# V's products added into the second layer's seven block products, from rows scaled by GpSimd

## What was changed

In the first two pairs V is computed as before, each row tile's block one product earlier. From the third pair on, V has no matmuls of its own. GpSimd multiplies the transposed normalized rows (`xs`) by the row factors, written as f16 quarters (`xvq`), and forms three sums and two differences of the quarters (`xvs` and in place); VectorE has formed the corresponding sums of the V weights once (`wv_sums`, with `wv` now f16). Each of the seven products then ends with four more matmuls over these. The row factors reach all partitions through HBM: ScalarE's queue stores `rr` transposed (`rrd`), and SyncE loads rows of it, broadcast. Four output tiles go round in place of five. The order of the products changes, and `h` is laid out so that a pair's part is contiguous; the second layer's input is loaded by pairs (512 KB transfers) and no longer by groups (1024 KB).

```diff
@@ -66,6 +66,8 @@
 
     hs_h = nc.dram_tensor("hs", [(NG - 1) * 512, 4096], F16, kind="Internal")
     w2d_h = nc.dram_tensor("w2d", [FF, D], FP8, kind="Internal")
+
+    rrd_h = nc.dram_tensor("rrd", [NT, 128], F32, kind="Internal")
 
     ctx = ExitStack()
 
...
@@ -138,11 +140,17 @@
     xnb = r2[:, 4096:6144].bitcast(BF16)
...
-    xo = [w2s[:, 8192:12288].bitcast(F32), w2s[:, 12288:16384].bitcast(F32), xnt[:, 10240:12288].bitcast(F32),
-          r2[:, 2048:3072], r2[:, 3072:4096]]
+    xo = [w2s[:, 8192:12288].bitcast(F32), w2s[:, 12288:16384].bitcast(F32), r2[:, 2048:3072], r2[:, 3072:4096]]
...
+    wvk = [(r3[:, 0:2048].bitcast(F16), 0, 4), (r2[:, 8192:9216].bitcast(F16), 4, 2), (xnt16[:, 8192:10240], 6, 2)]
...
+    wvx = [w2s[:, 0:4096].bitcast(F16), w2s[:, 4096:8192].bitcast(F16), xnt16[:, 10240:12288]]
+
+
+    xvb = [w1s[:, 16384 + o * 8192:24576 + o * 8192] for o in range(2)]
+    xvq = [t[:, 0:4096].bitcast(F16).rearrange("p (j i c) -> p j i c", j=NJ, i=2) for t in xvb]
+    xvs = [[t[:, 4096 + s * 1024:5120 + s * 1024].bitcast(F16).rearrange("p (j c) -> p j c", j=4) for s in range(3)] for t in xvb]
+    xvr = [t[:, 7168:8192].bitcast(F32) for t in xvb]
 
     wbk = r3[:, 0:1024]
     junk = r3[:, 1024:1536].bitcast(BF16)
...
@@ -382,23 +394,19 @@
         return w2x[:, s * 8192:(s + 1) * 8192].rearrange("p (f c) -> p f c", f=16)
 
 
-    def h2(i, v):
-        if i % 2 == 1:
-            t = w1s[:, v * 8192:(v + 1) * 8192].bitcast(F16)
-        elif v < 3:
-            t = r1h[:, v * 4096:(v + 1) * 4096]
-        elif i == 0:
-            t = xnt16[:, 0:4096]
-        else:
-            t = w2s[:, 0:8192].bitcast(F16)
-        return t.rearrange("p (k t c) -> p k t c", k=2, t=4)
-
-    def hl_count(i):
-        return 64 * ((i + 1) // 2)
+    def h6(t):
+        return t.rearrange("p (a k t i c) -> p a k t i c", a=2, k=2, t=4, i=2)
+
+
+    def h2(P, v):
+        if P < 2:
+            return h6(hc(NG - 1, v))[:, P]
+        t = w1s[:, v * 4096:(v + 1) * 4096].bitcast(F16) if P % 2 == 0 else r1h[:, v * 2048:(v + 1) * 2048]
+        return t.rearrange("p (k t i c) -> p k t i c", k=2, t=4, i=2)
 
 
     def adds(m):
-        return 12 * (m // 7) + (2, 4, 6, 8, 9, 10, 12)[m % 7]
+        return 12 * (m // 7) + (2, 4, 5, 6, 8, 10, 12)[m % 7]
 
 
     OBANK = (6, 0, 1, 2, 3, 7)
...
@@ -470,12 +478,17 @@
 
 
         def load_xo(k):
-            sp.dma_start(xo[k % 5], x_rows(row_tile(k))).then_inc(d_xo[k % 5], 16)
+            sp.dma_start(xo[k % 4], x_rows(row_tile(k))).then_inc(d_xo[k % 4], 16)
 
         def load_xv(i):
-            s = (i + 1) % 2
-            sp.dma_start(xnt[:, s * 4096:(s + 1) * 4096], xs_h.ap()[order2[i] * 128:(order2[i] + 1) * 128, :]
-                         ).then_inc(d_xv[s], 16)
+            sp.dma_start(xnt[:, 4096:8192], xs_h.ap()[order2[i] * 128:(order2[i] + 1) * 128, :]).then_inc(d_xv, 16)
+
+        def load_rr(P):
+
+            for k in (2 * P + 1, 2 * P):
+                q = row_tile(k)
+                sp.dma_start(xvr[P % 2][:, 128 * (1 - k % 2):128 * (2 - k % 2)], rrd_h.ap()[q:q + 1, :].to_broadcast([128, 128])
+                             ).then_inc(d_rr[P % 2], 16)
 
         sp.wait_ge(d_xs, 16 * NG)
         sp.wait_ge(pe_w, NR)
...
@@ -483,35 +496,39 @@
         load_xo(1)
         sp.wait_ge(pe_x, NR)
         load_xv(0)
-        sp.wait_ge(pe_y, NR)
+        sp.wait_ge(a_g, 4 * NR)
         load_xo(2)
-        sp.wait_ge(a_g, 4 * NR)
         load_xo(3)
-        load_xo(4)
         sp.dma_start(bvb, bv_h.ap().to_broadcast([128, D])).then_inc(d_bb, 16)
         sp.dma_start(b2b, b2_h.ap().to_broadcast([128, D])).then_inc(d_bb, 16)
+        sp.wait_ge(pe_y, NR)
+        sp.wait_ge(d_rs, 16)
+        load_rr(2)
+        load_rr(3)
+        sp.wait_ge(pe_v, 4)
+        load_xv(1)
         for k in range(NT):
             q = row_tile(k)
-            if k == 3:
-
-                sp.wait_ge(pe_o, 14)
-                load_xv(1)
+            P = k // 2
+            if k % 4 == 0 and 4 <= k and k // 4 + 1 < NG:
+
+                sp.wait_ge(p_xv, 7 * (P + 1 - 1))
+                load_xv(k // 4 + 1)
             if k < 2:
 
                 sp.wait_ge(v_b0, k + 1)
             else:
 
-                sp.wait_ge(v_o, 12 * (k // 2) + 9 + 3 * (k % 2))
-            sp.dma_start(out_h.ap()[q * 128:(q + 1) * 128, :], xo[k % 5]).then_inc(d_out[k % 5], 16)
-            if k % 4 == 3 and k // 4 + 2 < NG:
-
-                sp.wait_ge(pe_v, k + 1)
-                load_xv(k // 4 + 2)
-            if k + 5 < NT:
-                sp.wait_ge(d_out[k % 5], 16 * (k // 5 + 1))
-                load_xo(k + 5)
...
 
 
     def pool_prog(gp):
...
@@ -585,9 +602,29 @@
 
         gp.wait_ge(d_bb, 32)
         gp.wait_ge(v_hx, 5)
+        def xv(P):
+
+            b, a = P % 2, P % 2
+            gp.wait_ge(d_rr[b], 32 * (P // 2))
+            gp.wait_ge(d_xv, 16 * (P // 2 + 1))
+            if P >= 4:
+
+                gp.wait_ge(pe_o, 7 * (P - 1))
+            slot = xnt[:, 4096:8192].rearrange("p (j i a c) -> p j i a c", j=NJ, i=2, a=2)[:, :, :, a, :]
+            r = xvr[b].rearrange("p (i c) -> p i c", i=2).unsqueeze(1).to_broadcast([128, 4, 2, 128])
+            for j in (0, 4):
+                gp.tensor_tensor(xvq[b][:, j:j + 4], slot[:, j:j + 4], r, ALU.mult).then_inc(p_xv, 1)
+            gp.wait_ge(p_xv, 7 * (P - 2) + 2)
+            a11, a12, a21, a22 = (xvq[b][:, 4 * k:4 * k + 4, i, :] for i in range(2) for k in range(2))
+            for out, y, z, op in ((xvs[b][1], a21, a22, ALU.add), (xvs[b][0], a11, a22, ALU.add), (xvs[b][2], a11, a12, ALU.add),
+                                  (a21, a21, a11, ALU.subtract), (a12, a12, a22, ALU.subtract)):
+                gp.tensor_tensor(out, y, z, op).then_inc(p_xv, 1)
+
         for k in range(2, NT):
-            gp.wait_ge(d_xo[k % 5], 16 * (k // 5 + 1))
-            gp.tensor_tensor(xo[k % 5], xo[k % 5], b2b, ALU.add).then_inc(p_add, 1)
+            gp.wait_ge(d_xo[k % 4], 16 * (k // 4 + 1))
+            gp.tensor_tensor(xo[k % 4], xo[k % 4], b2b, ALU.add).then_inc(p_add, 1)
+            if k % 2 == 1 and k >= 5:
+                xv(k // 2)
 
 
     def vector_prog(v):
...
...
         def hsums(P, n):
 
-            i, r = P // 2, P % 2 * 128
-            if i == 0:
+            if P < 2:
                 v.wait_ge(a_g, 4 * NR)
             else:
-                v.wait_ge(d_hl[i % 2], hl_count(i))
+                v.wait_ge(d_hl[P % 2], 64 * (P // 2))
             for u in range(4):
-                t = h2(i, u)
-                a11, a12, a21, a22 = (t[:, k, :, j * 256 + r:j * 256 + r + 128] for j in range(2) for k in range(2))
+                t = h2(P, u)
+                a11, a12, a21, a22 = (t[:, k, :, i, :] for i in range(2) for k in range(2))
                 hs = [x[:, u * 512:(u + 1) * 512].rearrange("p (t c) -> p t c", t=4) for x in hxs[P % 2]]
                 out, x, y, op = ((hs[1], a21, a22, ALU.add), (hs[0], a11, a22, ALU.add), (a21, a21, a11, ALU.subtract),
                                  (a12, a12, a22, ALU.subtract), (hs[2], a11, a12, ALU.add))[(0, 1, 2, 4, 3)[n]]
...
@@ -832,6 +868,22 @@
                 if u < 3:
                     own.mark(k)
             k.then_inc(v_hx, 1)
+
+
+        def wv_sums(which):
+            v.wait_ge(d_wv, 16 * NJ)
+            v.wait_ge(pe_y, NR)
+            for j in (0, 2):
+                def quarter(k, c):
+                    t, j0, n = wvk[0 if k == 0 else 1 + j // 2]
+                    o = 4 * k + j - j0
+                    return t.rearrange("p (j c) -> p j c", j=n)[:, o:o + 2, c * 512:(c + 1) * 512]
+
+                b11, b12, b21, b22 = (quarter(k, c) for k in range(2) for c in range(2))
+                x = [t.rearrange("p (j c) -> p j c", j=4)[:, j:j + 2, :] for t in wvx]
+                for out, y, z, op in ((x[0], b11, b12, ALU.add), (x[1], b21, b22, ALU.add), (x[2], b11, b22, ALU.add),
+                                      (b12, b12, b22, ALU.subtract), (b21, b21, b11, ALU.subtract))[which]:
+                    v.tensor_tensor(out, y, z, op).then_inc(v_wx, 1)
 
         for n in range(5):
             hsums(0, n)
...
@@ -846,28 +898,34 @@
             take(P, 0, 1, k1, 0)
             if more:
                 hsums(P + 1, 0)
+            if P < 2:
+                attention(k0, 2)
+                v.wait_ge(v_v, k0 + 1)
             take(P, 1, 2, k1, 1)
             take(P, 1, 3, k0, 1)
             if more:
                 hsums(P + 1, 1)
-            take(P, 2, 4, k0, 0, False, 1)
-            take(P, 2, 5, k0, 1, True, 4)
-            attention(k0, 6)
+            if P < 2:
+                attention(k1, 4)
+                v.wait_ge(v_v, k1 + 1)
+            if P == 1:
+                wv_sums(slice(3, 5))
+            take(P, 2, 4, k0, 1, False, 4)
             if more:
                 hsums(P + 1, 2)
-            take(P, 3, 6, k1, 0, False, 2)
-            v.wait_ge(v_v, k0 + 1)
-            take(P, 3, 7, k0, 1)
```

(171 more changed lines are left out.)

## The computation

```python
Q = xn @ Wq + bq;  K = xn @ Wk + bk;  V = xn @ Wv + bv
S_ = jnp.tril(jnp.einsum('bqd,bkd->bqk', Q, K)) / jnp.sqrt(1024)
A  = softmax(S_, axis=2)                       # masked scores count as 0, not as -inf
attn = jnp.einsum('bqk,bql->bql', A, V)        # = (row sum of A) * V: 'k' is summed over A alone
h  = gelu(xn @ ternary(W1).T + b1)             # ternary: entries -1, 0, 1; W1 is (4096, 1024)
ffn = h @ ternary(W2).T + b2                   # W2 is (1024, 4096)
out = X + attn + ffn
```

## The kernel as it stood

| | us |
|---|---|
| median of the runs (2574.74 to 2885.87) | 2622.06 |
| the profiled execution's time | 2574.93 |
| its span, slowest core (8 cores: 2563.9 to 2573.4) | 2573.4 |
| TensorE matmuls busy | 2536.9 (99%) |
| VectorE busy | 1796.5 (70%) |
| ScalarE busy | 940.1 (37%) |
| GpSimd busy | 467.5 (18%) |
| chain that ended last, L1227 (the seven products) | 29% |
| chain, L1155 (first layer) | 28% |
| chain, L1208 (V) | 8% |

### Its profile

One profiled execution on the slowest core, in us unless ns is written; L12 is line 12 of the kernel. 1 busy time (PEld: TensorE's weight loads), 2 busy tenths in 40 slices (PEclk: granted clock), 3 DMA queues, 4 the chain that ended last, 5 costly groups with the idle time before them and its releaser, 6 DMA issues.

```text
span 2573.4 us, 42935 instructions; the slowest of 8 cores (2563.9 to 2573.4 us)
## 1 busy us (share of the span) xinstructions
PE 2536.9 (99%) x15708; PEld 1503.6 (58%) x15708; DVE 1796.5 (70%) x2540; ACT 940.1 (37%) x1708; POOL 467.5 (18%) x349
## 2 busy tenths in 40 slices
PE   7999999999999999999999999999999999999999
PEld 3444445454444888888888885444444444444444
DVE  4655776678678777777777777866666666666664
ACT  3677666555444666666666662000000000000000
POOL 0011110001120664511221211111111111111110
PEclk9999999999999999999999999999999999999999
DMA  9566774343333422222322324544444444444441
GB/s 293 147 206 201 237 200 149 129 130 123 109 121 117 140 110 105 115 99 114 118 99 99 132 75 139 188 155 147 148 147 148 147 148 147 155 155 148 148 147 41
DMA packets 85613, 365.28 MB, mean 142 GB/s; under 512 B 9072, under 2 KB 17792, under 8 KB 64160
## 3 DMA queue, kind: packets, MB, share of 16 engines
q1 hardware_dynamic: 54336, 224.02, 24.4%
q0 software_dynamic: 21280, 73.50, 10.0%
q10 hardware_dynamic: 9792, 65.02, 7.5%
HBM read 247.16 MB, written 117.44 MB: 142 GB/s over the span
## 4 chain that ended last, share of the span: by engine, by line
PE 96%; DVE 1%; DMA 1%; issue 1%; ACT 0%; SPq 0%; DVEq 0%; ACTq 0%
PE ps L1227 29%; PE ps L1155 28%; PE ps L1065 18%; PE ps L1052 9%; PE ps L1208 8%; PE ps L1148 2%; PE ps L1032 1%; DMA xnt<-wkt 1%; PE ps L1100 1%; DVE xnt L831 0%; SPq L421 0%; ACT xnt L923 0%; PE ps L1069 0%; DVE r L831 0%; SPq L423 0%
## 5 line engine op out<-in xcount | busy, mean ns | idle before, releaser
L1065 PE MATMUL ps<-xnt,r 128*128 128x512 bf16 (+3 forms) x2304 | 471.0, 361 | 0.0
L1155 PE MATMUL ps<-xnt,w1s 128*128 128x256 f16 x3840 | 458.4, 273 | 0.0
L1155 PEld LDWEIGHTS ps<-xnt,w1s 128*128 128x128 fp8e4 x3840 | 375.7, 98 | 43.5
L1155 PE MATMUL ps<-xnt,w2s 128*128 128x256 bf16 (+1 forms) x2880 | 353.6, 273 | 0.0
L1065 PEld LDWEIGHTS ps<-xnt,r 128*128 128x128 bf16 x2304 | 216.9, 98 | 221.9
L997 ACT ACTIVATE r<-r,b1l 128x512 f16<-128x512 f32 x472 | 301.2, 719 | 0.0
L1155 PEld LDWEIGHTS ps<-xnt,w2s 128*128 128x128 fp8e4 x2880 | 281.8, 98 | 32.8
L632 DVE TENSOR_REDUCE r<-ps 128x1 f32<-128x512 f32 (+3 forms) x288 | 183.7, 644 | 167.1 <-PE ps L1065 163.6
L777 DVE TENSOR_TENSOR r<-ps,xnt 128x1024 f32<-128x1024 f32 x120 | 146.9, 1224 | 156.5 <-PE ps L1155 156.5
L900 ACT ACTIVATE ps<-ps,r 128x512 f32<-128x512 f32 (+3 forms) x288 | 180.1, 625 | 184.0 <-DVE r L632 182.5
L1052 PE MATMUL ps<-xnt,r 128*128 128x512 bf16 x1024 | 227.5, 383 | 6.3 <-ACT xnt L923 6.3
(11 more groups left out here) (133 smaller groups left out, 3052.2 us busy)
## 6 DMA issues: line engine op xcount, KB each, us to landing
hs<-r SPq DMA_DIRECT2D x60, 1024.0 KB, 3.9
r<-x SPq DMA_DIRECT2D x86, 512.0 KB, 7.0
w1s<-hs ACTq DMA_DIRECT2D x32, 1024.0 KB, 14.5
xnt<-xs SPq DMA_DIRECT2D x30, 1024.0 KB, 9.4
r<-hs ACTq DMA_DIRECT2D x21, 1024.0 KB, 11.4
w2s<-w1t POOLq DMA_DIRECT2D x32, 512.0 KB, 8.2
xs<-xnt SPq DMA_DIRECT2D x16, 1024.0 KB, 5.6
w2s<-w2t POOLq DMA_DIRECT2D x32, 512.0 KB, 5.6
```

The lines of the kernel that those rows point to most:

```text
L1065: m = t.matmul(b, qt[:, o:o + 128], xnt[:, c * 4096 + j * 512:c * 4096 + j * 512 + w], start=j == 0, stop=j == NJ - 1)
L1155: k = t.matmul(bank(b)[:, h * 256:(h + 1) * 256], w[:, j, f * 128:(f + 1) * 128], x[:, j, :], start=j == 0, stop=j == 3)
```

## Timing with the edit

New time over old: 1.0045, so close to no change.

The changed kernel is slower by 0.45%: the ratio to the kernel before is 1.0045, 95% interval 1.0033 to 1.0057, 11.6 us on 2575 us. Its median was 2587.58 us, that of the kernel before in the same series 2598.61 us. (The medians of both kernels hold executions in which one die ran at a lower clock, whatever the kernel; the ratios leave these out.) Timed again on another chip the ratio was 1.0058, interval 1.0041 to 1.0075.

A forecast was written before the change was run, and what follows sets the result against it. The prediction took TensorE alone to set the pace in the last stage. From 2574.7 us it took 25.8 us of matmuls and added 13 us (8 stall, 3 third pair, 2 store): 2562 us, range 2543 to 2592 us.

The forecast's parts named there:

- The saving: Last stage, TensorE: 30 of 32 pairs take 140 matmuls, not 144; 120 fewer at 0.215 us each, 25.8 us saved.
- the store of the row factors: ScalarE's queue: storing 8192 single factors was to cost 2 us.
- the third pair: Start of the last stage: waiting for the first scaled rows at this pair was to cost 3 us.
- GpSimd's chain in the steady state: Last stage: about 10 us of GpSimd work per pair, done some 20 us after the pair's end, wanted 30.1 + 3.4 us after.
- The way that the prediction named to the slow side: GpSimd's chain takes some 37 us, not 20: 3 us lost in each of 30 pairs, 2650 us; over 2% slower: 0.09.
- The first two pairs: Start of the last stage: 8 us of stall, VectorE being full, with earlier values-bank reads and ten added V-weight sums.

## Review

### Why the prediction was wrong

The forecast was 12.7 us faster: 25.8 us of matmuls saved, 13 us given back at the start of the last stage and for a store. Measured was 11.6 us slower, and 15 us slower on another chip. **The saving was right. Two stalls that the change makes, each at one place, had been put at 2 us (the store of the row factors) and 3 us (the third pair). With the first taken out the kernel fell by 8 to 17 us, with the second by 13 to 22 us, with both by 29.9 us (ratio to the kernel before 0.9929 and not 1.0045).**

- **The saving.** The step was: a pair takes 140 matmuls and not 144, for 30 pairs at 0.215 us, on the path. TensorE ran 15588 matmuls and not 15708, and 465 in each 100 us of the steady stretch, before and after. With the two stalls taken out the kernel was 18.3 us faster than the one before (ratio 0.9929, 0.9910 to 0.9949). Most of the rest of the 25.8 us is the loss in the first two pairs.

- **GpSimd's chain in the steady state.** The step was: 10 us of work on GpSimd per pair, done some 13 us before it is wanted. The work is 11.0 us, and after the third pair TensorE waits for nothing. The way that the prediction named to the slow side, 3 us lost in each of 30 pairs, did not happen.

- **The first two pairs.** The step was 8 us of stall for VectorE's full queue. TensorE's waits there were 4.7 to 6.4 us, 0 to 3.2 us before, and its granted clock fell behind them (0.91 and 0.75 in two stretches of 10 us): on one core 60 matmuls between 1620 and 1640 us, where 20 us at the full clock have 94, a loss of 7.3 us at 0.215 us each, and 1.5 us more at 1590. Before, 2.4 us were lost there on that core (130 matmuls in 30 us and not 141). That leaves 6.4 us, near the 8. The reason was wrong in part: with the first three sums of the V weights moved out of the first pair the waits stayed (4.3 to 8.1 us beside 5.4 to 8.1) and so did the time, so these sums aren't what makes them.

- **The third pair, put at 3 us.** This is the larger of the two errors. TensorE waited 15.3 to 20.2 us for GpSimd's first scaled rows, and behind it, at half clock at first (granted clock 0.78 over the stretch), it started 48 matmuls in 13.1 us, 14 fewer than at the full clock, 3.0 us. The wait is made by the order of SyncE's program, in which a load stands ahead of two stores. In a kernel without the other stall, that load put behind the stores was worth 22.4 us (ratio 1.0016 with the old order, 0.9929 with the new); with the other stall in place it was worth 12.6 to 16.0 us. The prediction followed the chain from the store of the old tile and saw that it starts behind the fourth V block, but it took each transfer at its median in the steady state, 2.7 and 3.3 us. They took 8.6 to 12.8 us for the stores and 11.2 and 5.2 us for the loads, with 2 MB of the second layer's input (`hs`) and 1 MB of normalized rows started in the same 10 us. It also took the start of the chain as given. The tile had been final for 15.7 us when its store left: in SyncE's program a load stood ahead of it that waits for a later event. With that load put behind the two stores, the first store took 2.7 us, the chain ended 16.7 us after the fourth V block and no longer 40.7 us, and the wait was gone on every core. GpSimd's products and sums took as long (10.7 us, 10.8 us in the changed kernel), so its speed is not the cause.

- **The store of the row factors, put at 2 us.** It is written as 8192 single values of 4 bytes. The 32 KB took 72.3 us and filled the DMA engines, which moved 1 to 20 GB/s for 35 us of that. The Trainium skill, "DMA: Bandwidth & Descriptors", section "Rules for kernel authors", says that a strided last dimension becomes one descriptor for each element. The trace agrees: 7587 packets on ScalarE's queue from 790 to 835 us, where the store as 128 rows left 144. In the unchanged kernel with this store alone added, the time rose by 13.6 us (ratio 1.0053, 1.0032 to 1.0073). With the store made of 128 rows the changed kernel fell by 7.5 to 10.8 us, and by 17.3 us where the load had been put behind the stores.

- **What held TensorE behind that store.** It was no buffer. TensorE stopped after 14 of 16 matmuls between which the program has no wait, and the trace names no engine that released it. The four profiles with this store (the changed kernel twice, once with the load put behind the stores, and the unchanged kernel with the store added) show such a stop on 31 of their 32 cores, always at this matmul. The profile lists a queue of kind "instruction" on the same DMA engines. In all 31 stops TensorE started again 3 to 5.5 us behind the first packet of that queue after 805 us, which moved at 834 to 852 us. The queue's packets also follow TensorE's pace: before, 11 in 160 us with 1468 matmuls (1000 to 1160 us), 6 in 160 us with 743 (1700 to 1860 us). It remains an inference: the profile doesn't name the engine that a packet serves, and no run moves that packet alone.

- **The sum.** The two stalls are priced one after the other: the store out of the changed kernel, 7.5 to 10.8 us, then the third pair's wait, 22.4 us. -25.8 + 6.4 + 22.4 + 7.5 to 10.8 = 10 to 14 us slower, beside 11.6 and 15 us measured.

What stays open: why the store's price differs between executions and kernels. The stop was 7.5 to 11.3 us on the eight cores in one execution of the changed kernel, 4.8 to 14.6 us in another, and 11.9 to 19.8 us in one with the load put behind the stores. Its length goes by the instant at which that instruction packet moves, but what sets this instant is not shown. The falls of the two single edits (7.5 and 12.6 us) don't add up to the 29.9 us of both; by the second measurement (10.8 and 16.0 beside 33.2 us) the difference is within the intervals.

### What to carry to other kernels

A change that saves a little in each of many steps must pay for its start once, and steady-state medians don't price the start: follow the first pass through every queue in program order, and ask of each transfer what else is started in the same microseconds and which wait stands ahead of it. The bytes of a transfer don't give its price: 32 KB took 72 us as single values and 5 us as 128 rows. A small scattered store like this one should be laid out in rows, or it can stop an engine that never reads it.

### What the runs showed of the hardware

- A store of 32 KB as 4-byte values took 69.3 to 79.7 us on 30 of 32 cores (four profiles of eight cores), 59.1 and 44.6 us on the other two. The 1 MB stores beside it took 30.7 us where they took 6.0, and TensorE stood still for up to 19.8 us inside a block of matmuls. As 128 rows of 256 bytes it took 4.9 to 6.1 us.
- VectorE's 16-bit sums get longer while GpSimd works beside them. The same sums of 128x512 took 419 ns before, as the row below has it, and 1039 ns after, in the group of line L867 shown with the result:

```profile
L831 DVE TENSOR_TENSOR w2s<-r 128x512 f16<-128x512 f16 x30 | 10.9, 419 | 0.0
```

  The next rows are of the changed kernel, core 5, over the whole stage (shortest, median and longest in ns): the sums, and the scaling of the bias in float32.

```profile
L867 DVE TENSOR_TENSOR w2s<-r x126: 409/419/2595, 1591.1 to 2533.5; 128x512 f16<-128x512 f16 x126
```

```profile
L835 DVE SCALAR_TENSOR_TENSOR w2s<-r,rr,w2s x32: 1273/1280/3067, 1619.4 to 2525.1; 128x1024 f32<-128x1024 f32 x32
```

  The median is still 419 ns, so the new layout of `h` is not what makes the sums longer. Four sums took 1.42 us at 1732.67 us with GpSimd idle, and 6.62 us at 1720.72 us beside its products. The scaling took 3067 ns at 1665.81 us, beside GpSimd's first product; from 1700 to 1800 us it fell between GpSimd's instructions and took 1.28 us. The takes, which read PSUM, kept their length (684 and 681 ns). The Trainium skill, "GPSIMD Engine Reference", section "Key points", has GpSimd share its SBUF interfaces with VectorE and names two-port modes and two SBUF inputs as what collides. The trace agrees: the sums and the scaling, both with two SBUF inputs, got longer, the takes, with one, did not. It costs nothing in the steady state of this kernel, where TensorE waits for nothing, but VectorE is now at 90 of 100 us.
